# Attention, two gated mixers and a recurrent layer on eight cores: one array of row roots at the beginning, and the second half's key convolution split in two

## The edit

At the beginning the loads are reordered (the first quad, then the query and key weights, then the second quad). Statistics and roots are taken by quads; both squares, for the layer norm and the RMS norm, are formed from the variance, and one root of an array with both is taken. The rows for attention (`tn`) are made straight from `X` and turned first; the rows for the mixing branch (`xn`) and the three mixing weights are turned between the projections.

At the end of attention the key convolution of the second half is made in two parts: the first three tiles of it (384 columns) in slots 59 to 65, with statistics, root, rows and transposes, the last tile (128 columns) behind the last slot. The control products are split: alpha and beta behind the last tile, the output gates (128 columns) later. The order of the first half's products and state steps and of the second half's front changes on all three engines, and some PSUM banks with it. `PART_TILES[1]` are tiles 0 to 2, `PART_TILES[2]` is tile 3.

Left out below are semaphore bookkeeping, declarations, bank numbers, the VectorE form of the control step of both halves (which now takes alpha and beta alone) and the ends of the two long lists, in which the state steps 4 to 15 of the first half follow with the rest of the second half between them. The indentation is cut by eight.

```diff
...
 decI = sb("decI", [P, NB, CH, SUB])
-x1T_last = sb("x1T_last", [P, 3 + CH * P])
 Pc_last = sb("Pc_last", [P, GH, SUB])
+PART_TILES = {1: slice(0, CH - 1), 2: slice(CH - 1, CH)}
+PART_COLUMNS = {x: slice(t.start * P, t.stop * P) for x, t in PART_TILES.items()}
+def part_bank(x):
+    n = PART_COLUMNS[x].stop - PART_COLUMNS[x].start
+    return bank(3 + x)[:, 0:n]
...
+LAST = {"stats": 59, "root": 60, "xn": 61, "turn": 63, "x1T": 64, "conv": 65}
 READS = [(1, 0, 3), (1, 3, CH)]
...
-    for i in range(QUADS):
-        sp.dma_start(X[:, i * 4:(i + 1) * 4, :], x_dram[:, i * 4:(i + 1) * 4, :]).then_inc(S("x_loaded"), 16)
+    sp.dma_start(X[:, 0:4, :], x_dram[:, 0:4, :]).then_inc(S("x_loaded"), 16)
     sp.dma_start(rms_w[:, :], A["L0_attn_rms_w"].rearrange("(d a) -> d a", a=1)).then_inc(S("rms_loaded"), 16)
-    sp.dma_start(mu[:, 0:1], A["L0_ffn_mu_r"].rearrange("(d a) -> d a", a=1)).then_inc(S("mu_loaded"), 16)
-    sp.dma_start(mu[:, 2:3], A["L0_ffn_mu_k"].rearrange("(d a) -> d a", a=1)).then_inc(S("mu_loaded"), 16)
+    sp.dma_start(wq_sb[:, :, :], A["L0_attn_wq"].rearrange("h d e -> d h e")).then_inc(S("wqk_loaded"), 16)
+    sp.dma_start(wk_sb[:, :, :], A["L0_attn_wk"].rearrange("h d e -> d h e")).then_inc(S("wqk_loaded"), 16)
+    sp.dma_start(X[:, 4:8, :], x_dram[:, 4:8, :]).then_inc(S("rest_loaded"), 16)
+    sp.dma_start(mu[:, 0:1], A["L0_ffn_mu_r"].rearrange("(d a) -> d a", a=1)).then_inc(S("rest_loaded"), 16)
+    sp.dma_start(mu[:, 2:3], A["L0_ffn_mu_k"].rearrange("(d a) -> d a", a=1)).then_inc(S("rest_loaded"), 16)
+    sp.dma_start(wg_sb[:, :], A["L0_attn_w_gates"]).then_inc(S("wv_loaded"), 16)
+    sp.dma_start(wv_sb[:, :, :], A["L0_attn_wv"].rearrange("h d e -> d h e")).then_inc(S("wv_loaded"), 16)
     sp.dma_start(pad[:, :], A["pad"]).then_inc(S("w3_loaded"), 16)
...
         sp.dma_start(w3[:, i, :], A["L0_ffn_" + name]).then_inc(S("w3_loaded"), 16)
-    sp.dma_start(wg_sb[:, :], A["L0_attn_w_gates"]).then_inc(S("wv_loaded"), 16)
-    sp.dma_start(wv_sb[:, :, :], A["L0_attn_wv"].rearrange("h d e -> d h e")).then_inc(S("wv_loaded"), 16)
-    sp.dma_start(wq_sb[:, :, :], A["L0_attn_wq"].rearrange("h d e -> d h e")).then_inc(S("wqk_loaded"), 16)
-    sp.dma_start(wk_sb[:, :, :], A["L0_attn_wk"].rearrange("h d e -> d h e")).then_inc(S("wqk_loaded"), 16)
     sp.dma_start(w12[:, 0, :].rearrange("p (t d) -> p t d", t=FT),
...
-    first_root(rstd[:, :], ve[:, :], rms2[:, :], 1)
-    first_root(rrms[:, :], ve[:, :], rms2[:, :], 2)
-    act.wait_ge(S("halo_zero"), 1)
-    act.wait_ge(S("w3_turned"), 1)
-    act.activation(w3T[:, :, :], bank(0)[:, 0:384].rearrange("p (i d) -> p i d", i=3), ACT.Copy).then_inc(S("w3T_ready"), 1)
-    turned_x(0)
+    def turned_w3():
+        act.wait_ge(S("w3_turned"), 1)
+        act.activation(w3T[:, :, :], bank(7)[:, 0:384].rearrange("p (i d) -> p i d", i=3), ACT.Copy).then_inc(S("w3T_ready"), 1)
+    for i in range(QUADS):
+        rows = slice(4 * i, 4 * i + 4)
+        first_root(roots[:, :, rows], squares[:, :, rows], root_logs[:, :, rows], i + 1)
...
+    def l_x1T(x):
+        if x == 1:
+            act.activation(x1T_last[:, 0:3], x1T[:, CH * P - 3:], ACT.Copy)
+        columns = PART_COLUMNS[x]
+        cp(x, x1T_last[:, 3 + columns.start:3 + columns.stop], bank(6 if x == 2 else 0)[:, 0:columns.stop - columns.start],
+           "x1T_ready", "xn1_turned")
     def f_x1T(s):
-        if s:
-            act.activation(x1T_last[:, 0:3], x1T[:, CH * P - 3:], ACT.Copy)
         cp(s, x1T_of(s)[:, :], bank(6), "x1T_ready", "xn1_turned")
-        if s:
-            return
...
+    def l_key_sigmoid(x, steps):
+        for func, bias, scale, before, done in (((ACT.Exp, 0.0, -1.0, "conv1_done", "ce1_e"), (ACT.Ln, 1.0, 1.0, "ce1_e", "ce1_l"),
+                                                 (ACT.Exp, 0.0, -1.0, "ce1_l", "ce1_s"))[i] for i in steps):
+            part = flat_row(ce, 1)[:, PART_COLUMNS[x]]
+            cp(x, part, part, done, before, func, bias=bias, scale=scale)
+    def l_out_gates():
+        for there, here, func, bias, scale, before, done in ((ctl, sg, ACT.Exp, 0.0, -1.0, "ctg_ready", "og_e"),
+                                                             (sg, ctl, ACT.Ln, 1.0, 1.0, "og_e", "og_l"),
+                                                             (ctl, sg, ACT.Exp, 0.0, -1.0, "og_l", "og_s")):
+            cp(1, here[:, :, CTL:], there[:, :, CTL:], done, before, func, bias=bias, scale=scale)
...
     def front_slot(k):
+        if k == LAST["root"]:
+            first_root(rstd[:, CH:TILES - 1], ve[:, CH:TILES - 1], rms2[:, CH:TILES - 1], 4)
+        if k == LAST["x1T"]:
+            l_x1T(1)
         if k == 64:
...
         if k == 65:
-            b_inverse(0)
+            b_inverse(0, range(NB - 1))
         if k == FRONT["stats"]:
...
     def after_attention():
-        first_root(rstd[:, CH:], ve[:, CH:], rms2[:, CH:], 4)
-        b_join(0)
-        f_x1T(1)
-        f_sigmoids(1, 0, 6)
+        first_root(rstd[:, TILES - 1:], ve[:, TILES - 1:], rms2[:, TILES - 1:], 5)
+        b_inverse(0, (NB - 1,))
+        l_key_sigmoid(1, (0, 1))
+        l_x1T(2)
+        l_key_sigmoid(1, (2,))
+        b_join(0, (0,))
+        f_sigmoids(1, 3, 3)
+        l_key_sigmoid(2, (0, 1, 2))
+        f_la(1)
         l_squares(1)
-        f_la(1)
         f_logs(1)
         f_gam(1)
+        b_join(0, (1,))
         f_keys(1, (1,))
-        b_maps(0)
         b_first(1, 1)
...
         f_sigmoids(1, 6, 3)
+        l_out_gates()
+        b_maps(0)
         l_values()
...
     place_q(0, 1)
+    act.wait_ge(S("halo_zero"), 1)
+    turned_x(0)
     even_values(0)
+    turned_w3()
     even_values(1)
...
-    pe.wait_ge(S("ident_set"), 1)
-    pe.wait_ge(S("w3_loaded"), 64)
-    for i in range(3):
-        ins = pe.transpose(bank(0)[:, i * P:(i + 1) * P], w3[:, i, :], ident[:, :])
-    ins.then_inc(S("w3_turned"), 1)
-    def turn(i):
+    def turn_w3():
+        pe.wait_ge(S("TT_ready"), 1)
+        pe.wait_ge(S("w3_loaded"), 64)
+        for i in range(3):
+            ins = pe.transpose(bank(7)[:, i * P:(i + 1) * P], w3[:, i, :], ident[:, :])
+        ins.then_inc(S("w3_turned"), 1)
+    def turn_x(i):
         pe.wait_ge(S("xn_ready"), i + 1)
...
         ins.then_inc(S("xn_turned"), 1)
+    def turn_t(i):
         pe.wait_ge(S("tn_ready"), i + 1)
...
+    def l_xn(x):
+        wait(x, "xn1_ready")
+        tiles = range(CH)[PART_TILES[x]]
+        for i, g in enumerate(tiles):
+            ins = pe.transpose(bank(6 if x == 2 else 0)[:, i * P:(i + 1) * P], xn1[:, g, :], ident[:, :])
+        ins.then_inc(S("xn1_turned"), 1)
     def f_xn(s):
...
+    def l_key_conv(x, those=range(4)):
+        wait(x, "x1T_ready")
+        pe.wait_ge(S("bin_step"), 3)
+        columns = PART_COLUMNS[x]
+        for k in those:
+            ins = pe.matmul(part_bank(x), taps[:, 1, k, :], x1T_last[:, columns.start + k:columns.stop + k], start=(k == 0), stop=(k == 3))
+        if those[-1] == 3:
+            ins.then_inc(S("qkv1_done"), 1)
     def l_conv(i, those=range(4)):
-        wait(1, "x1T_ready")
-        if i == 1:
-            pe.wait_ge(S("bin_step"), 3)
-        else:
-            wait(1, "Lc_ready")
+        wait(1, "Lc_ready")
         for k in those:
...
-    def f_control(s, halves=(0, 1)):
+    def f_control(s):
         if s == 0:
...
             pe.wait_ge(S("R_ready"), 5)
-            for g in range(CH):
-                ins = pe.matmul(bank(control_bank(s, 0))[:, g * CTL:(g + 1) * CTL], x1T_of(s)[:, g * P:(g + 1) * P],
-                                w_ctrl[:, 0:CTL], start=True, stop=True)
-            ins.then_inc(S("ctrl0_done"), 1)
-            return
-        for x in halves:
-            for g in range(2 * x, 2 * x + 2):
-                ins = pe.matmul(bank(control_bank(s, x))[:, (g % 2) * CT:(g % 2 + 1) * CT], x1T_of(s)[:, g * P:(g + 1) * P],
-                                w_ctrl[:, :], start=True, stop=True)
-            ins.then_inc(S(f"ctrl{x}_done"), 1)
+        else:
+            wait(2, "x1T_ready")
+        for g in range(CH):
+            ins = pe.matmul(bank(control_bank(s, 0))[:, g * CTL:(g + 1) * CTL], x1T_of(s)[:, g * P:(g + 1) * P],
+                            w_ctrl[:, 0:CTL], start=True, stop=True)
+        ins.then_inc(S("ctrl0_done"), 1)
+    def l_gates():
+        wait(1, "dec_ready")
+        for g in range(CH):
+            ins = pe.matmul(bank(control_bank(1, 1))[:, g * P:(g + 1) * P], x1T_of(1)[:, g * P:(g + 1) * P],
+                            w_ctrl[:, CTL:], start=True, stop=True)
+        ins.then_inc(S("ctrl1_done"), 1)
...
         else:
-            wait(s, "tok2_copied" if t else "dec_ready")
+            wait(s, "tok2_copied" if t else "ctl1_raw")
         pe.matmul(bank(hidden_bank(s, t)), w1T[:, t * P:(t + 1) * P], x1T_of(s)[:, :], start=True, stop=True).then_inc(S(f"ffn{t}_done"), 1)
...
     def front_slot(k):
+        if k == LAST["turn"]:
+            l_xn(1)
+        if k == LAST["conv"]:
```

(223 more changed lines are left out.)

68 lines of the change are left out of this document (25 added, 43 removed).

## What the kernel has to compute

```python
xn = _layernorm(x)                      # x: (4, 1024, 128)
# first layer, attention branch: 8 heads of 64
t = xn * rsqrt(mean(xn * xn, -1) + eps) * rms_w
gates = sigmoid(t @ w_gates)
q, k, v = t @ wq, t @ wk, t @ wv        # per head
attn = softmax(causal(q @ k.T * scale))
pred_values = sum_over_heads((attn @ v * gates) @ wo)
# first layer, mixing branch
xr = mu_r * xn + (1 - mu_r) * x_prev;  xk = mu_k * xn + (1 - mu_k) * x_prev
ffn0 = sigmoid(xr @ W_r.T) * (square(relu(xk @ W_k.T)) @ W_v.T)
x = x + pred_values + ffn0

xn = _layernorm(x)
# second layer, recurrent branch: 4 heads of 32
q_in, k_in, v_in = split(xn @ W_in)
ctrl = xn @ W_ctrl + b_ctrl             # alpha, beta (4 heads each), output gates (128)
q, k = l2norm(silu(conv4(q_in))), l2norm(silu(conv4(k_in)))
v = silu(conv4(v_in))                   # causal depthwise convolution, 4 taps
alpha, beta, og = sigmoid(alpha_in) * 0.98 + 0.01, sigmoid(beta_in), sigmoid(og_in)
for each step:
    old = state @ k_t
    state = alpha * (state - beta * old k_t') + beta * v_t k_t'
    read = rmsnorm(state @ q_t)
    out = og * (read @ W_out + b_out) * sigmoid(ramp_logit)
# second layer, feed-forward branch
ffn1 = gelu(xn @ binarised(w1).T + b1) @ binarised(w2).T + b2
x = x + out + ffn1
```

## The kernel as it stood

| | |
|---|---|
| median of 3 runs | 301.66 us (300.77 to 302.45) |
| the profiled execution, its own time | 301.44 us |
| span of its slowest core (others 297.5 to 299.1) | 299.6 us |
| TensorE matmuls busy | 254.9 us (85%) |
| VectorE busy | 188.2 us (63%) |
| ScalarE busy | 141.3 us (47%) |
| GpSimd busy | 65.0 us (22%) |
| chain that ended last | PE 70%, DVE 14%, ACT 9%, issue 4%, DMA 1% |

### Its profile

One profiled execution on the slowest core, in us unless ns is written; L12 is line 12 of the kernel. 1 busy time (PEld: TensorE's weight loads), 2 busy tenths in 40 slices (PEclk: granted clock), 3 DMA queues, 4 the chain that ended last, 5 costly groups with the idle time before them and its releaser, 6 DMA issues.

```text
span 299.6 us, 6582 instructions; the slowest of 8 cores (297.5 to 299.6 us)
## 1 busy us (share of the span) xinstructions
PE 254.9 (85%) x2597; PEld 178.9 (60%) x2597; DVE 188.2 (63%) x454; ACT 141.3 (47%) x325; POOL 65.0 (22%) x69
## 2 busy tenths in 40 slices
PE   0499688989897899899899999997897898998764
PEld 0335446455555576586667767666866454998653
DVE  3615657785753567597955579986558685574444
ACT  1223534644635455659444455555525076844311
POOL 1300130001397000375404000041014100440600
PEclk9999989999999999999999999999799799999955
DMA  4747000000000000000000000000000000000001
GB/s 106 173 102 210 0 2 1 2 0 0 2 0 2 0 4 0 0 2 2 0 2 1 2 3 3 0 2 2 0 0 2 2 3 0 2 0 4 3 2 35
DMA packets 9694, 5.10 MB, mean 17 GB/s; under 512 B 5184, under 2 KB 9152, under 8 KB 9664
## 3 DMA queue, kind: packets, MB, share of 16 engines
q1 hardware_dynamic: 9664, 4.68, 6.4%
HBM read 4.42 MB, written 0.26 MB: 16 GB/s over the span
## 4 chain that ended last, share of the span: by engine, by line
PE 70%; DVE 14%; ACT 9%; issue 4%; DMA 1%; POOL 0%; SPq 0%; ACTq 0%; DVEq 0%
PE ps_all L1598 11%; PE ps_all L1618 10%; PE ps_all L1581 8%; PE ps_all L1344 7%; PE ps_all L1178 6%; PE ps_all L1231 3%; ACT PT L1030 3%; PE ps_all L1420 3%; PE ps_all L1130 2%; ACT Pbuf L1039 2%; PE ps_all L1605 2%; PE ps_all L1649 2%; PE ps_all L1633 1%; PE ps_all L1333 1%; PE ps_all L1257 1%
## 5 line engine op out<-in xcount | busy, mean ns | idle before, releaser
L2215 DVE TENSOR_REDUCE nb<-ps_all 128x1 f32<-128x128 f32 (+7 forms) x64 | 45.3, 751 | 23.0 <-PE ps_all L1605 22.8
L1030 ACT ACTIVATE PT<-ps_all 128x384 f32<-128x384 f32 (+3 forms) x48 | 21.9, 489 | 56.3 <-PE ps_all L1581 56.3
L1618 PE MATMUL ps_all<-PT,V 128*64 128x128 f32 x576 | 38.5, 277 | 11.3 <-ACT PT L1030 11.0
L1039 ACT ACTIVATE Pbuf<-ps_all,nb 128x128 f32<-128x128 f32 (+7 forms) x64 | 46.8, 742 | 1.7 <-DVE nb L2215 1.6
L1581 PE MATMUL ps_all<-ident,Pbuf 128*128 128x128 f32 x288 | 43.9, 279 | 1.7 <-ACT Pbuf L1039 0.9
L1618 PEld LDWEIGHTS ps_all<-PT,V 128*64 128x64 f32 x576 | 31.4, 136 | 18.4 <-issue 17.5
L2099 DVE COPY PT<-ps_all 128x384 f32<-128x384 f32 (+3 forms) x48 | 25.2, 552 | 24.8 <-PE ps_all L1581 24.5
L1598 PE MATMUL ps_all<-K,Qp 64*128 64x512 f32 (+3 forms) x192 | 40.2, 523 | 0.1
L1581 PEld LDWEIGHTS ps_all<-ident,Pbuf 128*128 128x128 f32 x288 | 31.2, 140 | 7.6 <-issue 5.0
L1598 PEld LDWEIGHTS ps_all<-K,Qp 64*128 64x128 f32 x192 | 16.1, 188 | 15.3 <-issue 14.0
L1420 PEld LDWEIGHTS ps_all<-St,Qp 128*128 128x128 f32 x62 | 10.5, 205 | 8.7 <-DVE St L2046 5.8
(11 more groups left out here) (259 smaller groups left out, 453.8 us busy)
## 6 DMA issues: line engine op xcount, KB each, us to landing
taps<-taps_dram SPq DMA_DIRECT2D x1, 768.0 KB, 5.2
X<-in_L_attn_tokens_dram SPq DMA_DIRECT2D x2, 256.0 KB, 3.2
hT<-in_L_ffn_w_dram SPq DMA_DIRECT2D x2, 256.0 KB, 6.0
Tt<-unit_dram SPq DMA_DIRECT2D x2, 256.0 KB, 7.4
kqT<-in_L_attn_wv_dram SPq DMA_DIRECT2D x1, 256.0 KB, 4.3
wq_sb<-in_L_attn_wq_dram SPq DMA_DIRECT2D x1, 256.0 KB, 5.1
wk_sb<-in_L_attn_wk_dram SPq DMA_DIRECT2D x1, 256.0 KB, 6.4
wo_sb<-in_L_attn_wo_dram SPq DMA_DIRECT2D x1, 256.0 KB, 6.4
```

The source lines that it names most:

```text
L1030: act.activation(turned_weights(p, 1)[:, first * P:last * P], turn_bank(part)[:, 0:(last - first) * P], ACT.Copy).then_inc(S("PTb_copied"), 1)
L1039: act.activation(weights_of(p, hh)[:, 0:W], heads_banks(p, hh)[:, 0:W], ACT.Exp, bias=nb[:, u:u + 1], accum_out=rs[:, u:u + 1]).then_inc(S ...
L1618: ins = pe.matmul(bank(5)[64 * hh:64 * hh + 64, pair * P:(pair + 1) * P], V[:, j, (2 * pair + hh) * E:(2 * pair + hh + 1) * E], turned_wei ...
L2215: v.tensor_reduce(nb[:, u:u + 1], heads_banks(p, hh)[:, 0:W], AX.X, ALU.max, negate=True).then_inc(S("max_ready"), 1)
```

## On the chip

Slower: a run takes 3.4% more time than it did.

The changed kernel takes 312.35 us (310.99 to 314.43, 4 runs), the kernel before beside it 302.06 us. The ratio is 1.034 (95% interval 1.028 to 1.040): about 10 us slower. Medians here are of all executions and ratios of the fast ones alone, because a few executions of any kernel fall in a second, slower state; one of the five with the semaphore's value changed did (the other four have a median of 308.33 us, all five 308.6).

A forecast was written before the change was run, and what follows sets the result against it. TensorE was taken to bind most of the span (254.9 us busy of 299.6), a serial chain the beginning. 301.7 - 3.4 (beginning) - 3.0 (end of attention) = 295.3 us, range 291.8 to 299.2.

The forecast's parts named there:

- The first term: At the kernel's beginning: projections start near 10.5 us instead of 14.51, a gain counted as 3.4 us.
- the second term: End of attention: key convolution moved into the last slots, keys perhaps 7 us earlier; a gain estimated at 3.0 us.
- The slots: Last attention slots: 2.6 us of key convolution moved in, partly into idle slots, less 2.3 us of new VectorE work.
- The slower outcome: New VectorE work delays the last slots; first half's state chain ends about 6 us later: 303.5 us, chance 0.04 slower.

## Afterwards

### Why the prediction was wrong

**What it said, and what came.** It forecast 295.3 us: 3.4 us from the new beginning and 3.0 us from the divided key convolution at the end of attention. The kernel took 312.35 us. The first term was right (the beginning alone gained 3.3 us). The second had the wrong sign: it was a loss of 13 us, the difference to the 299.35 us of the beginning alone.

**The main cause** is the new order of the lists behind the last slot, not the earlier start and not mainly the divided convolution. With the beginning alone the kernel took 299.35 us (0.989 of the time before). With beginning and divided convolution, but the old order of the lists, it took 301.54 us (0.997). With the new order it took 312.35 us (1.034). The order is thus worth 3.7%, some 11 us. Two waits make most of it:

- VectorE waits for one product too many. Behind the last slot TensorE makes two products for the first half, Y and ZY, each in two parts a and b. It makes ZYa before Yb now, but the semaphore that they share is still counted in the old order, so VectorE's step that needs ZYa (the join) waits until Yb is done. The norms of the second half's keys stand behind that join on VectorE. On core 3 the join started 3.1 us late, and TensorE then stood 2.75 us before its next product, W. Changing that one value brought 312.35 to 308.6 us.
- TensorE and VectorE wait for the query. Its rows were placed between the fourth and sixth state steps, where ScalarE's part of them was not done yet: ScalarE first had its gelus, a table load of 1.28 us and three steps of 0.65 us over the query. TensorE stood 4.6 us and VectorE 4.7 us, with other work behind in their lists. Both pauses of TensorE, 2.75 and 4.63 us, stand alike on all eight cores. Moving the query's rows back behind the eleventh and twelfth steps brought 312.35 to 308.28 us, and this work filled the time.
- With both edits the kernel took 304.25 us, 2.85% less of the time before. The remaining 0.9% of the order, up to 301.54 us, was not taken apart. It falls on the stretch from the last tile to the first state step, 36.1 us against 28.2 us in the old order, of which the state steps give 5.7 us back; a part of this is only where the query's convolution stands, ahead of the first step in the new order and behind it in the old one.

**The lower clock came with both waits.** Twice the share that is missing from the granted clock, times the span, is the time at 1.2 GHz instead of 2.4 GHz, if only those two levels occur. By the means of the cores it was 19 us before, 36 us in the changed kernel, 30 us with the first wait removed, 28 us with the second and 25 us with both. The windows of core 3 tell two of its spells apart (stretch, length, busy PE, PEld, DVE, ACT, POOL, granted clock, DMA share, GB/s). The changed kernel:

```profile
224.00:228.00 4.00, 3.27 (x35) 2.90 (x37) 2.37 (x3) 0.60 (x1) 1.96 (x2) 0.57 0.00 0
254.00:262.00 8.00, 5.36 (x27) 5.37 (x28) 3.52 (x10) 3.89 (x7) 2.01 (x3) 0.57 0.01 3
```

With the semaphore's value changed, and then with the query's rows later:

```profile
222.00:252.00 30.00, 23.41 (x364) 16.09 (x362) 19.64 (x54) 14.62 (x24) 1.94 (x2) 1.00 0.01 2
```

```profile
230.00:270.00 40.00, 35.27 (x440) 27.74 (x432) 25.63 (x79) 20.47 (x35) 6.14 (x7) 1.00 0.01 2
```

The spell from 224 us stands behind the pause of 2.75 us and is gone when that pause is gone; the one from 254 us stands behind the pause of 4.63 us and goes with that one, though a shorter one then follows at 270 us. A third spell, right behind the last tile, is as long in both kernels (granted clock 0.72 from 208 to 214 us before, 0.58 from 214 to 218 us in the changed kernel); it only falls on other matmuls, so that the 16 of ZYa took 3.34 us in the changed kernel and 1.87 us before, when the 32 of Y lay in it. The Trainium skill, TensorE: Matmul & The Clock Gate, says in Part 1 that the throttled state is the default and that activity releases it; the spells behind these two pauses agree with that. How much of each edit's gain is the wait and how much the clock was not separated.

**The beginning** was to start the projections near 10.5 us and give 0.8 us back for transposes moved between them. They started at 10.11 us and the moved transposes took 0.77 us. 3.4 us were forecast; the kernel with the beginning alone took 1.1% less, 3.3 us, though in the one profiled execution of each its cores were only 2.1 us shorter on the mean. Of the 4.4 us by which the projections start earlier, 2.1 us were left in the changed kernel by the first finished tile. On core 3 the mixing branch's matmuls, two of 512 columns and eight of 128, took 1.46 and 1.92 us, and 1.03 and 1.05 us before, in a spell of the lower clock ahead of that tile that seven of its eight cores show, and only one of the kernel before.

**The slots** were named as a place of loss, with 2.3 us of new VectorE work, and 2.6 us of convolution was to fit in idle time. They lengthened by 1.4 us, all in the last interval between two added tiles (the last two additions on core 3, first before, then changed):

```profile
186.43 0.28 DVE L2186 TENSOR_TENSOR X<-X,ps_all 128x128 f32<-128x128 f32 x1
...
209.01 0.25 DVE L2186 TENSOR_TENSOR X<-X,ps_all 128x128 f32<-128x128 f32 x1
```

```profile
183.81 0.28 DVE L2317 TENSOR_TENSOR X<-X,ps_all 128x128 f32<-128x128 f32 x1
...
207.78 0.25 DVE L2317 TENSOR_TENSOR X<-X,ps_all 128x128 f32<-128x128 f32 x1
```

That is 22.58 us against 23.97. In this interval TensorE is busy 19.31 us before and 21.46 after, VectorE 18.46 and 20.47, so each has some 2 us more to do and only 0.6 to 0.8 us of it fits in idle time. Which of the two weighs more was not separated. All kernels with the divided convolution show 160.2 us from the first tile to the last, whatever their order behind, against 158.8 without it.

**The step that failed** is the second term: that the keys come perhaps 7 us earlier, and that this gives 3.0 us through idle time and moved work. First, the keys' interval was costed by the lengths of the key steps alone, as if each engine could take them up at once; the lists in which they stand were not followed. From the last added tile to the masked key products, with which the second half's solve begins, it was 23.2 us before and 21.5 us in the changed kernel on core 3, so 1.8 us earlier. Second, earlier keys were taken for an earlier end. With the semaphore's value changed they came after 17.7 us, 5.5 us earlier than before, and the kernel still took 308.6 us. With the divided convolution and the old order they came after 18.4 us, 4.8 us earlier, and from the last tile to the end it took 88.5 us on the mean of the cores, against 88.6 before: nothing was gained there, and the slots cost 1.4 us. Third, the new places in the lists were given no price: neither the join that stands ahead of the key norms nor ScalarE's chain ahead of the query's rows was followed, and these two waits are 2.85% of the time before.

The slower outcome that the prediction named was new VectorE work in the last slots and a first half's state chain that ends about 6 us later, for 303.5 us; all outcomes slower by over 0.5% together had a chance of 0.04. (Its parts do not add up to that time: 301.7 less 3.4, plus 6, is 304.3.) The last state step came 9.9 us later, at 298.2 instead of 288.3 us on the mean of the cores. So the place was right, and the reason was another: the slots gave 1.4 us, and the two waits, which it did not name, most of the rest. What the output gates' products ahead of the state chain cost by themselves was not measured.

### What to carry to other kernels

Where several signals share one counting semaphore, a new order of the producer changes what every wait on it means: a consumer may wait for a later product, and nothing looks wrong but a wait that ends with an instruction whose output the consumer does not read. Before a list is reordered, follow each moved item to its slowest producer on the other engines, and ask what stands behind it in its own list. Shorter steps ahead of a stretch in which TensorE is nearly full gain little: keys that came 4.8 us earlier left the time from the last tile to the end as it was. A new pause there costs about its length: without TensorE's pause of 2.75 us the kernel was 3.8 us shorter, and without that of 4.63 us 4.1 us, the spells of the lower clock behind them included.

### What the runs showed of the hardware

- The switch of ScalarE's tables cost 1.3 us, nearly all of it the load of 1.28 us: in the changed kernel on core 3 a load began at 247.62 us, 0.01 us after the copy before it ended, and the first gelu at 248.92 us, 0.02 us after the load. The Trainium skill, ScalarE: Activation LUTs, under "What ACT_TABLE_LOAD costs", gives 1283 ns for the load, which the trace agrees with, and about 1380 ns of drain besides, which this trace does not show; here the measurement decides.
- TensorE stopped in the middle of ZYb, a row of 16 equal matmuls, after 7 of them, behind 128 small ones (32x32), and the trace gives no releaser. The stop was 0.25 to 1.61 us in the changed kernel (on seven cores; 1.04 us on core 3), 1.04 to 1.59 us with the semaphore's value changed and 1.04 to 1.60 us with the query's rows later besides. Its cause stays open.
- Not every pause brought the lower clock: on core 3 with the semaphore's value changed TensorE stopped for 1.59 us ahead of 228.98 us, and the granted clock stayed at 1.00 from 222 to 252 us. Behind the pauses of 2.75 and 4.63 us of the changed kernel it fell to 0.57 in the windows above.
